# One fp32 matmul per recurrence step in place of five fp16 matmuls, in an RNN with a mixture of experts behind it

**Profile.** One profiled execution on the slowest core, in us unless ns is written; L12 is line 12 of the kernel. 1 busy time (PEld: TensorE's weight loads), 2 busy tenths in 40 slices (PEclk: granted clock), 3 DMA queues, 4 the chain that ended last, 5 costly groups with the idle time before them and its releaser, 6 DMA issues.

```text
span 336.1 us, 15291 instructions
## 1 busy us (share of the span) xinstructions
PE 327.7 (97%) x5966; PEld 263.9 (79%) x5966; DVE 170.0 (51%) x1439; ACT 212.5 (63%) x1713; POOL 1.1 (0%) x15
## 2 busy tenths in 40 slices
PE   5999999999999999999999999999999999999996
PEld 4777878788787887878788787887878888787876
DVE  2775455454454535445454554545445354454545
ACT  5996666566666656666566666566566565666652
POOL 1000000000000000000000000000000000000000
PEclk9999999999999999999999999999999999999999
DMA  7600000000000000000000000000000000000000
GB/s 265 224 2 3 3 6 5 2 7 3 6 5 7 2 2 8 4 6 4 2 8 3 7 2 7 5 2 7 2 7 5 2 7 3 6 5 7 2 2 12
DMA packets 4391, 5.57 MB, mean 17 GB/s; under 512 B 2656, under 2 KB 2912, under 8 KB 4320
## 3 DMA queue, kind: packets, MB, share of 16 engines
q1 hardware_dynamic: 4176, 4.53, 4.0%
q10 hardware_dynamic: 144, 0.07, 0.1%
HBM read 4.07 MB, written 0.52 MB: 14 GB/s over the span
## 4 chain that ended last, share of the span: by engine, by line
PE 97%; issue 1%; DMA 1%; ACT 1%; DVE 0%
PE mask L534 21%; PE early L523 21%; PE pre L511 17%; PE z L560 11%; PE y L570 11%; PE pre L506 4%; PE early L518 3%; PE pre L534 3%; PE mask L591 1%; PE z L582 1%; DMA head_x_sb<-in_head_x_dram 1%; PE z L591 1%; PE z L542 1%; PE z L602 0%; PE pre L612 0%
## 5 line engine op out<-in xcount | busy, mean ns | idle before, releaser
L282 ACT ACTIVATE hi<-early 128x2 f16<-128x2 f32 x511 | 88.0, 172 | 113.9 <-PE early L523 111.3
L368 DVE CUSTOM_DVE_ANT_0 lo<-state,hi 128x2 f16<-128x2 f32 x512 | 81.6, 159 | 151.0 <-ACT state L276 122.6
L534 PE MATMUL mask<-Wh_pair,Wh_low 128*128 128x256 f16 (+2 forms) x612 | 140.3, 270 | 0.0
L511 PE MATMUL pre<-hi,Wh_pair 128*128 128x2 f16 x1022 | 96.2, 163 | 0.0
L523 PE MATMUL early<-head,Wh_pair 128*128 128x2 f16 x510 | 89.3, 175 | 1.9
L511 PE MATMUL pre<-lo,Wh_low 128*128 128x2 f16 x511 | 89.7, 176 | 0.0
L518 PE MATMUL early<-xp,ident_up 128*128 128x2 f16 x511 | 88.4, 173 | 0.3 <-ACT xp L292 0.2
L278 ACT ACTIVATE head<-pre 128x2 f16<-128x2 f32 x511 | 86.4, 169 | 0.0
L276 ACT ACTIVATE state<-pre 128x2 f32<-128x2 f32 x512 | 80.6, 157 | 1.0 <-PE pre L614 1.0
L523 PEld LDWEIGHTS early<-head,Wh_pair 128*128 128x128 f16 x510 | 49.2, 97 | 33.5
L518 PEld LDWEIGHTS early<-xp,ident_up 128*128 128x128 bf16 x511 | 49.6, 97 | 21.4 <-ACT xp L292 0.9
(11 more groups left out here) (84 smaller groups left out, 282.0 us busy)
## 6 DMA issues: line engine op xcount, KB each, us to landing
W_sb<-in_W_dram SPq DMA_DIRECT2D x3, 512.0 KB, 5.4
W_sb<-in_W_dram SPq DMA_DIRECT2D x6, 256.0 KB, 6.6
out_dram<-y_sb SPq DMA_DIRECT2D x16, 32.0 KB, 1.5
x_sb<-in_xT_dram SPq DMA_DIRECT2D x1, 480.0 KB, 7.5
b_sb<-in_bias_dram SPq DMA_DIRECT2D x1, 256.0 KB, 7.6
head_x_sb<-in_head_x_dram SPq DMA_DIRECT2D x1, 96.0 KB, 2.3
head_h_sb<-in_head_h_dram ACTq DMA_DIRECT2D x1, 65.0 KB, 2.2
small_sb<-in_small_dram SPq DMA_DIRECT2D x1, 8.0 KB, 7.3
```

What stands on the lines that cost most here:

```text
L282: nc.scalar.activation(columns(hi, q, s), early[:, 0, :], ACT.Tanh, scale=1 / PRE).then_inc(e_ready, 1)
L368: return nc.vector.tensor_tensor_reduce(out=out, in0=v, in1=v_hi, scale=UP, scalar=0.0, op0=ALU.subtract, op1=ALU.max, accum_out=extreme[: ...
L511: return nc.tensor.matmul(columns(pre, q, s), weights, state_part, start=False, stop=True, skip_group_check=True)
L534: nc.tensor.matmul(bank[:, 2 * N:2 * N + n], Wh_low[:, :], stream[:, 0:n], start=True, stop=True)
```

**Old kernel.**

| what | value |
|---|---|
| time, median of 3 | 338.2 us |
| profiled execution's own time | 338.22 us |
| span of the profiled execution | 336.1 us |
| TensorE matmuls (PE) busy | 327.7 us, 97% |
| TensorE weight loads (PEld) busy | 263.9 us, 79% |
| ScalarE (ACT) busy | 212.5 us, 63% |
| VectorE (DVE) busy | 170.0 us, 51% |
| granted TensorE clock over the span | 0.999 |

**Reference program.**

```python
xp = einsum('bld,de->ble', x, Wx)
def step(h, xt):
    h_new = tanh(xt + h @ Wh)            # h: 2 x 128, fp32, 512 steps one after the other
    return (h_new, h_new)
_, hs = scan(step, h0, swapaxes(xp, 0, 1))
expert = argmax(hs @ Wr + br)
out = x + W2[expert] @ gelu(W1[expert] @ hs + b1[expert]) + b2[expert]
```

**Patch.** The state becomes one fp32 tile in SBUF, written by one tanh. A step is one fp32 matmul of `Wh` and that state. The estimate, `early`, `head`, `xp16`, the scaled copies of `Wx`, `Wh` and the identity, and the factor 2^8 in `pre` go away. VectorE makes `hi` and `lo` for the experts from the fp32 states, three times a chunk (16, 14 and 2 steps). The router of a chunk starts one slot later, the expert passes are 7 in the first seven slots that have any, and the columns of `keep_busy` are other numbers.

```diff
+PARTS = ((16, 0, 16), (30, 16, 30), (0, 30, 32))
-S_MASK = 2
+S_ROUTE = 1
+S_MASK = S_ROUTE + 2
-ROOM = [0 if s < S_MM else 4 if s in S_XP else 6 for s in range(C)]
+ROOM = [0 if s < S_MM else 4 if s in S_XP else 7 if s < S_MM + 7 else 6 for s in range(C)]
@@ fill_behind
     if c == 0:
-        return 448 if s in S_XP0 else 576 if s < C // 2 else 704
+        return 384 if s in S_XP0 else 576
     if s < S_MM:
-        return (512, 704, 384, 448, 640, 704)[s]
+        return 384 if s in (S_MASK, S_MASK + 1) else 576
@@ ScalarE, step
-                nc.scalar.activation(state[:, 0, :], columns(pre, q, s), ACT.Tanh, scale=1 / PRE).then_inc(s_ready, 1)
-                rounded = head[:, :] if t else columns(hi, q, s)
-                nc.scalar.activation(rounded, columns(pre, q, s), ACT.Tanh, scale=1 / PRE).then_inc(h_ready, 1)
-            def estimate(t, q, s):
-                act.wait_ge(early_made, t)
-                nc.scalar.activation(columns(hi, q, s), early[:, 0, :], ACT.Tanh, scale=1 / PRE).then_inc(e_ready, 1)
+                nc.scalar.activation(state[:, q, s, :], pre[:, q, s * B:(s + 1) * B], ACT.Tanh).then_inc(s_ready, 1)
@@ VectorE
-                low_part(columns(lo, q, s), state[:, 0, :], columns(hi, q, s), 0).then_inc(lo_ready, 1)
+            def split_states(c, which):
+                _, begin, end = PARTS[which]
+                own = [buf[:, c % 2, begin:end, :].rearrange("p s b -> p (s b)") for buf in (state, hi, lo)]
+                dve.wait_ge(s_ready, c * C + end)
+                nc.vector.tensor_copy(own[1], own[0]).then_inc(hi_ready, 1)
+                dve.wait_ge(hi_ready, len(PARTS) * c + which + 1)
+                low_part(own[2], own[0], own[1], 0).then_inc(lo_ready, 1)
@@ TensorE, step
-                nc.tensor.matmul(early[:, 0, :], ident_up[:, :], columns(xp16, q, s), start=True, stop=False)
...
-                nc.tensor.matmul(early[:, 0, :], Wh_pair[:, 0, :], rounded, start=False, stop=True)\
-                  .then_inc(early_made, 1)
-                for i in (1, 0):
-                    add_state(Wh_pair[:, i, :], columns(hi, *before(q, s)))
-                pe.wait_ge(lo_ready, t)
-                add_state(Wh_low[:, :], columns(lo, *before(q, s))).then_inc(summed, 1)
+                if t:
+                    pe.wait_ge(s_ready, t)
+                    q_before, s_before = before(q, s)
+                    last = state[:, q_before, s_before, :]
+                else:
+                    pe.wait_ge(head_h_loaded, 16)
+                    last = cond_sb
+                nc.tensor.matmul(pre[:, q, s * B:(s + 1) * B], Wh_sb, last, start=False, stop=True,
+                                 skip_group_check=True).then_inc(summed, 1)
@@ TensorE, router
-                if s == 0:
+                if s == S_ROUTE:
+                    pe.wait_ge(lo_ready, len(PARTS) * (c + 1))
```

More of the change, by code:

```diff
@@ L31 @@
 HALF = E // 2
-QUARTERS = 4
-S_XP, S_XC = (9, 15, 21, 27), 29
-S_XP0, S_XC0 = (19, 23, 27, 30), 31
-ROOM = [0 if s < S_MM else 4 if s in S_XP else 6 for s in range(C)]
+S_XP = (10, 16, 22, 28)
+S_XP0 = (19, 23, 27, 30)
+ROOM = [0 if s < S_MM else 4 if s in S_XP else 7 if s < S_MM + 7 else 6 for s in range(C)]
 BIAS = (None, None)
@@ L105, in build @@
         Wr_sb, br_sb = small_sb[:, 0:E], small_sb[0:N, E:2 * E]
-        Wx_up = sb("Wx_up", [D, D])
-        Wh_pair = sb("Wh_pair", [D, 2, D], F16)
-        Wh_low = sb("Wh_low", [D, D], F16)
+        busy = sb("busy", [D, 2, D], F16)
         Wr_pair = sb("Wr_pair", [D, 2, E], F16)
@@ L118, in build @@
         ident16 = sb("ident16", [128, 128], BF16)
-        ident_up = sb("ident_up", [128, 128], BF16)
         desc = sb("desc", [N, E])
         table = sb("table", [D, 2])
-        h0_up = sb("h0_up", [D, B])
-        xp16 = sb("xp16", [D, 2, N], F16)
-        head = sb("head", [D, B], F16)
+        state = sb("state", [D, 2, C, B])
         hi = sb("hi", [D, 2, C, B], F16)
@@ L149, in build @@
         pre = ps("pre", [128, 2, 512])
-        state = ps("state", [128, 256, B])
-        early = ps("early", [128, 256, B])
-        mask = ps("mask", [128, 512])
+        mask = ps("mask", [128, 2, 512])
+        spare = ps("spare", [128, 512])
         z = ps("z", [128, 2, 512])
@@ L168, in build @@
         pads_zeroed = sem("pads_zeroed")
[L169 to L173, removed]
+        busy_ready = sem("busy_ready")
         wr_cast = sem("wr_cast")
@@ L182, in build @@
         b_split = sem("b_split")
-        xp_made = sem("xp_made")
-        xp16_ready = sem("xp16_ready")
         summed = sem("summed")
-        early_made = sem("early_made")
-        e_ready = sem("e_ready")
         s_ready = sem("s_ready")
-        h_ready = sem("h_ready")
+        hi_ready = sem("hi_ready")
         lo_ready = sem("lo_ready")
@@ L208, in build @@
         stored = [sem(f"stored_{q}") for q in range(2)]
-        state_flat = state[:, 0:HALF * N // B, :].rearrange("p k b -> p (k b)")
-        early_flat = early[:, 0:HALF * N // B, :].rearrange("p k b -> p (k b)")
         block = ctx.enter_context(nc.Block())
[L215 to L218, removed]
         def before(q, s):
@@ L228, in piece, with mask_of @@
             return slice(own * PIECE, (own + 1) * PIECE)
-        def mask_of(c, half):
-            second = z[:, 0, 0:HALF * N] if c < LAST else early_flat
-            return (mask[:, 0:HALF * N], second)[half].rearrange("p (e n) -> p e n", n=N)
+        def mask_of(half):
+            return mask[:, half, 0:HALF * N].rearrange("p (e n) -> p e n", n=N)
         def last_mask_copy(half):
-            return (pre[:, 1 - LAST % 2, 0:HALF * N], state_flat)[half].rearrange("p (e n) -> p e n", n=N)
+            return (pre[:, 1 - LAST % 2, 0:HALF * N], spare[:, 0:HALF * N])[half].rearrange("p (e n) -> p e n", n=N)
         def load_part(i, parts):
@@ L310, in ffn_slot @@
                         act.wait_ge(mask_made, 2 * c + half + 1)
-                        nc.scalar.mul(mask_up[:, experts, :], mask_of(c, half), UP).then_inc(mask_up_ready, 1)
+                        nc.scalar.mul(mask_up[:, experts, :], mask_of(half), UP).then_inc(mask_up_ready, 1)
                 for k in range(KB):
@@ L341, in _ @@
             nc.scalar.activation(table[:, 1:2], table[:, 0:1], ACT.Gelu)
-            act.wait_ge(head_h_loaded, 16)
-            nc.scalar.mul(Wh_pair[:, 0, :], Wh_sb, PRE).then_inc(wh_cast, 1)
-            nc.scalar.mul(Wh_low[:, :], Wh_sb, PRE / UP).then_inc(wh_low_ready, 1)
             for s in range(C):
                 step(s, 0, s)
-                if s == 0:
-                    take_projection(0, 0)
                 first_chunk_slot(s)
-                if s == S_XC0:
-                    take_projection(1, 1)
-                estimate_next(0, 0, s)
             for c in range(1, NCH):
-                q = c % 2
                 for s in range(C):
-                    step(c * C + s, q, s)
+                    step(c * C + s, c % 2, s)
                     ffn_slot(c - 1, s)
-                    if s == S_XC and c + 1 < NCH:
-                        take_projection(c + 1, 1 - q)
-                    estimate_next(c, q, s)
             for s in range(C):
@@ L373, in rest, with split_slot @@
                 return nc.vector.scalar_tensor_tensor(out, w, scale, w_hi, ALU.mult, ALU.subtract)
[L375 to L380, removed]
-                low_part(columns(lo, q, s), state[:, 0, :], columns(hi, q, s), 0).then_inc(lo_ready, 1)
+            def split_states(c, which):
[5 more added lines that the diff above has]
+                low_part(own[2], own[0], own[1], 0).then_inc(lo_ready, 1)
+            def split_slot(c, s):
+                for which, (slot, begin, end) in enumerate(PARTS):
+                    if slot == s:
+                        if slot >= end:
+                            split_states(c, which)
+                        elif c:
+                            split_states(c - 1, which)
             def ffn_slot(c, q, s):
@@ L385, in ffn_slot @@
                 chunk_lo = lo[:, q:q + 1, :, :].rearrange("p o s b -> p o (s b)")
-                if c == 0 and s == 0:
+                if c == 0 and s == S_ROUTE:
                     dve.wait_ge(br_ready, 1)
-                if s == 0:
+                if s == S_ROUTE:
                     dve.wait_ge(logits_made, c + 1)
@@ L395, in ffn_slot @@
                                                    ALU.is_equal, ALU.mult).then_inc(route_step, 1)
-                elif s == 1:
+                elif s == S_ROUTE + 1:
                     dve.wait_ge(route_step, 3 * c + 2)
@@ L407, in ffn_slot @@
                         dve.wait_ge(mask_made, 2 * c + 1 + half)
-                        nc.vector.scalar_tensor_tensor(hm_hi[:, experts, :], mask_of(c, half), UP,
+                        nc.vector.scalar_tensor_tensor(hm_hi[:, experts, :], mask_of(half), UP,
                                                        chunk_hi.to_broadcast([D, HALF, N]), ALU.mult, ALU.mult)\
@@ L465, in _ @@
```

(76 more changed lines are left out.)

**Effect.** The edit cost 41.1% of the run time.

The changed kernel took 477.3 us (median of 4 runs, 476.8 to 477.5) against 338.25 us: a ratio of 1.411, 95% interval 1.408 to 1.413. It is 139 us slower.

What follows compares the result with a forecast made beforehand. The prediction took the recurrence's chain as the bound: a loop of about 0.585 us, 0.043 less than before, saves 22 us in 512 steps, with about 17 us outside hardly touched. It forecast 316 us, 8 times in 10 between 301 and 333.

Steps and rivals of the forecast that it cites:

- the recurrence sets the time, with about 17 us outside it: Whole kernel: 512 steps 0.628 us apart take about 321.5 us; the 17 us ahead and behind hardly change.
- tanh, the hand-over to it and the hand-over back take 0.25 us: In each step: tanh 0.16 us, matmul's end to tanh 0.04 us, tanh's end to next weight load 0.05 us.
- the fp32 matmul takes about 0.335 us: In each step, first load to end: estimated 0.335 us, range 0.31 to 0.38 us, called the unknown.
- A projection's 0.30 us: Steady-state reading of a projection with half the weight columns, in the same two pieces; basis for the fp32 matmul's estimate.
- The first step's 0.63 us: The full-size fp32 matmul at the start took 0.63 us (3.76 to 4.39), on an engine that had just begun.
- 0.585: The new loop per step: about 0.585 us, 0.043 less than before, 22 us in 512 steps.
- fill the wait for tanh: Behind each step: expert passes and idle columns run during the wait for tanh and should mostly fit in it.
- some hundredths: Slots with a projection: their work may overrun the wait for tanh by some hundredths of a us.
- the strongest way to the other side: Fp32 matmul at 0.42 us: loop 0.67 us, kernel about 360 us; TensorE gaps lowering the clock likewise; slower 0.11.
- the prediction's own sum: The loop as four pieces: fp32 matmul, its end to tanh 0.04 us, tanh 0.16 us, to next load 0.05 us.

**Why the prediction was wrong.**

The main cause: with one fp32 matmul a step and the idle columns that the change puts beside it, TensorE stays at its lower clock level (1.2 GHz) through the whole recurrence, where the kernel before ran it at the higher one (2.4 GHz) from about 11 us on. The fp32 matmul on which every step waits then takes about 0.62 us and the step 0.90 us in the mean, against 0.628 us before; over 512 steps that is the 139 us by which the kernel got slower. Shown by the kernel that differs from the changed one only in one and a half times the useless columns behind each step and 12288 of them ahead of the first: it took 359.5 us instead of 477.3, its fp32 weight loads 189 ns instead of 333, its steps 0.658 us. With twice the useless columns and nothing ahead of the first step it took 362.3 us.

**That the recurrence sets the time, with about 17 us outside it: right.** The changed kernel's steps run from 4.4 to 464 us of a span of 475.7.

**That tanh, the hand-over to it and the hand-over back take 0.25 us: right.** They took 0.26 us (0.03, 0.17 and 0.06) in the changed kernel, and about as much in the plain steps of its variants, as long as no idle columns stood in the way of the next load. Right too was the load that waits together with its matmul for the state: the fp32 weights were never loaded while tanh ran.

**That the fp32 matmul takes about 0.335 us, "0.31 to 0.38 us": the step that failed, in two parts.** The larger part is the level it was read at. A projection's 0.30 us was read in a stretch in which TensorE ran at the higher level among many fp16 matmuls, and was carried over into a kernel that had taken many of them away. The changed kernel's own took 0.62 us. The first step's 0.63 us was put down to "an engine that had just begun", which was so, but the changed kernel never got out of that state. When 12288 idle columns were put ahead of the first step, and the columns behind the steps left as the change has them, steps took 0.65 us at first and 0.88 us from near 19.8 us on, where the granted clock goes from 1.00 to 0.50; that kernel took 480.1 us. The Trainium skill, on the page "TensorE: Matmul & The Clock Gate", section "What's actually happening", says of the clock that "the default state is throttled, and activity releases the throttle". The traces agree as to the start: the three idle matmuls of a step take 0.64 us at the start of both kernels, and 0.41 us once the level has risen, in the kernel before from 11.33 us on. But not any activity does it: matmul records over 99% of the changed kernel's span did not.

The level matters to the new step much more than to the old one: the old step took 0.63 us at the lower level and 0.62 us at the higher in the first chunk, the new one 0.88 and 0.65 us, as its time lies in the fp32 matmul.

The smaller part is the size at the higher level: 0.38 us (12.61 to 12.99 in the kernel with 12288 columns ahead), the top of the estimate. A plain step is then 0.64 us and not 0.585. So the change would have lost even with the clock held: the kernel with one and a half times the idle columns took 359.5 us, and without the 7 us of columns ahead of its steps it would still be 13 us over the kernel before (an estimate). An fp32 matmul comes as two loads and two matmuls, the second load 0.11 us behind the first, while fp16 loads of the same 128 columns follow each other about 0.03 us apart; the four fp16 matmuls on the old chain took 0.30 us (172.98 to 173.28), less than this one. The section "Weight-path perf modes — Fast Weight Load (FWL) and DoubleRow" of that page has the fast weight load on when the weights are 128 and their type is not fp32, and the traces agree: one load took 189 ns in fp32 and 97 ns in fp16 at the higher level.

In numbers: from 0.658 us a step, in the kernel with one and a half times the idle columns, to 0.90 us is 0.24 us a step for the clock, about 124 us in 512 steps. From 0.628 to 0.658 us is 0.03 us a step, about 15 us, for what is slower at the higher level too: the longer chain of the plain steps (0.645 us in the trace) is about 9 us of it, the long slots are the rest. Together this is the measured loss.

**That the expert passes and idle columns "fill the wait for tanh" and "mostly fit in it", with "some hundredths" more in a slot with a projection: right for most steps, mis-sized for the rest.** In the changed kernel a plain step in mid run took 0.85 us, a slot with a projection 1.13 us (56 of them) and the router's slot 1.23 us (15), where the kernel before has 0.63 or 0.64 us for all three. That is about 22 of the 139 us, most of it at the price of the lower level: with the clock held, in the kernel with one and a half times the idle columns, these slots took 0.70 and 0.85 us against 0.645 us for a plain one, about 7 us in all. The use of the idle columns is the clock, which they don't hold at this size: without any in the recurrence the kernel took 464.5 us, 13 us less than with them.

**That gaps might let the clock fall, as the strongest way to the other side: named, but priced at 360 us, and as a fall where the level never rose.** At 0.62 us for the fp32 matmul the prediction's own sum gives a loop of 0.87 us and 462 us in all. Gaps as the trigger are not shown: the matmul records cover 99% of the span, though their ends are modelled and short pauses inside a step could hide in them. With the fp32 matmul replaced by an fp16 one, and the same waits and idle columns, the level rose near 8.2 us and the kernel took 252.8 us; but its steps are shorter too, 0.51 us before the rise against 0.88 us. So what in the mix decides stays open: the fp32 matmul itself, or the longer step that it makes, of which matmuls with many columns fill a smaller part. No run here separates the two.

**What to carry to other kernels.**

A duration read from the trace belongs to the clock level of its stretch. When a change takes matmuls away from TensorE, price the loop at both levels, and don't take it that the new mix of matmuls will run at the level of the old one. Check it with a matmul whose shape did not change: if its spacing doubles while its code stands still, look at the clock before anything else. And where the level is in doubt, more idle columns are a cheap test: here twice as many, and nothing else, made the kernel 115 us faster (362.3 us instead of 477.3).

**What the runs showed of the hardware that had not been expected.**

- A granted clock of 1.00 in the profile is no proof of the higher level. The changed kernel shows it over all of its span although the three idle matmuls of a step take 0.64 us; the kernel with a rise before its fall shows 0.50 with the same three in the same 0.64 us.
- A busy share of 99% did not lift the level. In the changed kernel TensorE was at the lower one for 460 us and rose only in the tail, between 468.4 and 469.5 us, behind eight idle matmuls and a row of matmuls in fp16 and bf16.
- With the same 12288 columns ahead, a recurrence with 576 and 256 idle columns in most slots lost the level after 15 steps, and one with 864 and 384 held it for all 511.
- The same 576 idle columns stand behind each of the first steps in both kernels. Beside five small fp16 matmuls a step the level rose near 11.2 us; beside one fp32 matmul it did not rise.
- A mix can raise the level by itself: with 1152 and 512 columns a step it rose near 12.9 us, in the eighth step, with no unbroken stretch ahead.
